# A six-layer residual network on one core: the scaled residual split over ScalarE and VectorE or GpSimd, half-bank results, and the table base on ScalarE

## The chip, the cores and the metric

The kernel runs on one core of a Trainium2 chip. The metric is the device time in microseconds (us). Engines are named as in the profile: PE is TensorE, PEld its weight loads, DVE VectorE, ACT ScalarE, POOL GpSimd, SP SyncE. Each engine works through its own queue in order and waits for the others by semaphores.

## What is computed

Four sequences of 512 tokens of 128 features, fp32, go through six residual layers:

```python
x = x + 0.5 * _L0_ffn_ref(_layernorm(x), L0_ffn_weight)          # x @ sign(weight).T
x = x + _L0_attn_ref(_layernorm(x), log_A_real, log_A_imag, B_w, C_w, D_w)   # complex diagonal recurrence over time
x = x + 0.5 * _L0_ffn_ref(_layernorm(x), L0_ffn_weight)
x = x + 0.5 * _L1_ffn_ref(_layernorm(x), ...)                    # mixture of 8 experts, top 2, relu squared, plus a shared expert
x = x + _L1_attn_ref(_layernorm(x), Wq, Wk, Wv, Wo)              # linear attention, phi = elu + 1, 16 heads
x = x + 0.5 * _L1_ffn_ref(_layernorm(x), ...)
```

The recurrence per state is `nr = A_re*hr - A_im*hi + br; ni = A_re*hi + A_im*hr + bi`, with `A_re, A_im` from the two logarithms `log_A`. An expert computes `square(relu(x @ up.T)) @ down.T`, its input weighted by the score; the hidden width is 176.

## The kernel before

Layers are numbered 0 to 5; batches 0 to 3 are the four sequences. Each batch has its own tiles in SBUF: `x`, of 128 partitions by 4 token tiles (`NT`) by 128 features, `xn` for the normalised form, `xT` for the transposed one, `work` for everything between. PSUM has eight banks of 512 fp32 columns.

The unit of work is a step, keyed by batch, name and layer. A layer norm is `stats` (four `bn_stats` on VectorE), `moments` (four `bn_aggr`), `root` (two or four small GpSimd instructions with a power), `normalise` (four pieces of 128 columns, on ScalarE, VectorE or GpSimd), `turn` (four transposes on TensorE) and `evacuate` (PSUM to `xT`). Layers 0 and 2, the feed-forwards, have no `normalise`: they transpose `x` itself, multiply by sign weights from which the mean has been taken out, and the reciprocal deviation comes in at the end. There the step `residual` is four VectorE instructions, one per token tile:

```python
last = nc.vector.scalar_tensor_tensor(out=x[b][:, t, :], in0=y[:, P * t:P * (t + 1)],
                                      scalar=rstd[b][:, 2, t:t + 1], in1=x[b][:, t, :],
                                      op0=ALU.mult, op1=ALU.add)
```

In the other layers `residual` is one addition of 512 columns out of PSUM.

Layer 1, the recurrence, turns it into a real one by rotating with a table: `ssm_in` (two products), `ssm_rotate` (times `rot`), `ssm_sum`, `ssm_scan`, `ssm_back` (two), `ssm_out` (the `D` product of `xT`, then two parts). `rot` holds the powers of a unit complex number for 512 positions. A few dozen VectorE instructions on single columns (`tmp`) give its first value and `decay`; then nine doublings, of three instructions each, fill it, with a renormalisation (`unit`, four instructions) at levels 4 and 8. No rotation can start before the last doubling.

A mixture layer, 3 and 5, has `shared_up` (one product of 512 columns, and the 48 remaining hidden features with the 8 gate logits as two products of 64 output rows), `shared_relu`, `shared_square`, `gate`, `gate_exp`, thirteen `top2` steps on VectorE, and `low` (`xT` to bf16). Then for each of four token tiles the eleven 128-column units of the experts: `up` in three parts (4, 4 and 3 units), `weigh` (relu and weight, from PSUM to bf16 on VectorE), `hidden_turn` (transposes), `square` (ScalarE, out of PSUM) and `down`, all into one bank `y`. Step `down` 0 is the shared expert: four products of 128 columns, and two of 256 whose weights are padded with zeros so that both token tiles of a pair stand in the upper and the lower 64 partitions.

The order of each engine's queue comes from `plan()`, at build time. It walks through time with a table of costs per step, and each time takes, for the engine that can start first, the step of highest rank among those that can start within `LOOK`. A rank is the length of the way to the end plus numbers per name (`BOOST`), name and layer (`FINE`) and batch and layer (`STAGGER`). Steps with several possible engines go where they would end first, plus `RESERVE`. Where TensorE would stand for over 1 us, `plan()` puts `warm` products in, whose results nobody reads. A bank is taken by a step that `fills` it and is free after the one that `takes` it.

## Time and profile before

| | |
|---|---|
| median of three runs | 179.09 us (178.63 to 179.1) |
| the profiled execution | 178.71 us, span 176.8 us |
| busy, share of the span | PE 163.1 (92%), DVE 154.4 (87%), ACT 95.5 (54%), POOL 79.3 (45%) |
| instructions | 4213 |
| moved by DMA | 4.91 MB |
| mean granted clock of TensorE | 0.99 of full |

The span runs from the first to the last instruction of the profiled execution; the time of that execution is a little longer. An fp32 product shows as two records in the trace, so `x8` of such a line is four products. A timeline row merges neighbours of a kind. The duration of a TensorE record contains the way through the pipeline; what a product costs in a full queue is the distance of starts, which the chain of waits shows.

### The profile page before, as it was taken

The page shows a single profiled execution, that of the slowest core. Times are in us where ns is not written, and L with a number is a line of the kernel's source. Part 1 is how long each engine was busy: PE and PEld are TensorE (multiplying, and loading weights), DVE is VectorE, ACT ScalarE, POOL GpSimd, SP SyncE. Part 2 cuts the span into 40 slices and gives each one's busy share as a digit, 9 for nine tenths or more (in the row PEclk, how much of TensorE's full clock was granted, in tenths as well). Part 3 has the DMA queues.
Part 4 walks back from the last instruction along what each step waited for, and adds up shares of the span by engine and source line. Part 5 has one row for each costly group of instructions (what it writes and reads, how often), then busy time and mean ns, then how long its engine had stood idle before and what let it go on. Part 6 is the DMA issues. An engine that isn't in the chain of part 4 may idle for free.

```text
span 176.8 us, 4213 instructions
## 1 busy us (share of the span) xinstructions
PE 163.1 (92%) x1418; PEld 124.1 (70%) x1418; DVE 154.4 (87%) x573; ACT 95.5 (54%) x169; POOL 79.3 (45%) x154
## 2 busy tenths in 40 slices
PE   6997487969998999999999999999999999999992
PEld 2582245757857569857778786977868786788891
DVE  0599999799999989999989988869599999997952
ACT  3354415041735675069984916683638736884470
POOL 2064586887888843633000071763954292110000
PEclk9999889999999999999999999999999999999999
DMA  5980000000000000000000000000000002000023
GB/s 149 324 339 6 0 0 0 4 0 2 2 4 2 0 0 6 0 4 0 4 0 0 6 0 0 4 0 0 4 0 2 4 0 59 4 0 4 3 61 119
DMA packets 5252, 4.91 MB, mean 28 GB/s; under 512 B 368, under 2 KB 4592, under 8 KB 5232
## 3 DMA queue, kind: packets, MB, share of 16 engines
q1 hardware_dynamic: 5088, 4.43, 7.5%
q10 hardware_dynamic: 144, 0.22, 0.6%
q8 instruction: 12, 0.20, 0.5%
q14 instruction: 8, 0.07, 0.1%
HBM read 3.60 MB, written 1.05 MB: 26 GB/s over the span
## 4 chain that ended last, share of the span: by engine, by line
PE 85%; DVE 7%; ACT 3%; issue 2%; POOL 1%; DVEq 0%; POOLq 0%
PE bank L681 12%; PE bank L710 11%; PE bank L664 10%; PE bank L583 6%; PE bank L630 5%; PE bank L617 5%; PE bank L702 4%; PE bank L729 4%; PE bank L649 4%; PE bank L705 4%; PE bank L608 3%; PE bank L592 3%; PE bank L752 2%; PE bank L653 2%; PE bank L767 2%
## 5 line engine op out<-in xcount | busy, mean ns | idle before, releaser
L1184 DVE SCALAR_TENSOR_TENSOR work<-bank,picked 128x512 bf16<-128x512 f32 (+1 forms) x96 | 55.1, 638 | 2.0 <-PE bank L664 1.6
L841 ACT ACTIVATE work<-bank 128x1024 bf16<-128x1024 bf16 x32 | 32.1, 1020 | 9.5 <-PE bank L681 9.4
L815 ACT ACTIVATE xT<-bank 128x512 f32<-128x512 f32 x24 | 14.1, 597 | 41.2 <-PE bank L583 41.2
L681 PE MATMUL bank<-ident_b,work 128*128 128x128 bf16 x352 | 26.7, 219 | 0.2 <-DVE work L1184 0.2
L681 PEld LDWEIGHTS bank<-ident_b,work 128*128 128x128 bf16 x352 | 21.7, 97 | 7.2 <-issue 3.9
L914 POOL TENSOR_SCALAR rstd<-moments 128x4 f32<-128x4 f32 x24 | 6.2, 257 | 44.7 <-DVE moments L1077 43.8
L664 PE MATMUL bank<-up_w,xl 128*128 128x512 bf16 (+1 forms) x96 | 25.9, 362 | 0.1
L710 PE MATMUL bank<-down_w,work 128*128 128x128 bf16 x352 | 24.3, 219 | 0.0
L710 PEld LDWEIGHTS bank<-down_w,work 128*128 128x128 bf16 x352 | 21.7, 98 | 2.8
L1072 DVE BATCH_NORM_STATS2 stats<-x 128x6 f32<-128x128 f32 x96 | 22.8, 278 | 0.5 <-DMA x<-in_u 0.4
L931 POOL TENSOR_TENSOR work<-work 128x512 f32<-128x512 f32 (+1 forms) x13 | 10.9, 842 | 16.2 <-PE bank L640 9.4
L921 POOL TENSOR_TENSOR rstd<-rstd,neg_half 128x4 f32<-128x4 f32 x16 | 16.9, 1056 | 1.3
L958 POOL TENSOR_SCALAR xn<-x,rstd 128x128 f32<-128x128 f32 x32 | 14.2, 458 | 0.7
L844 ACT ACTIVATE work<-bank 128x768 bf16<-128x768 bf16 x16 | 13.0, 813 | 2.5 <-PE bank L681 2.2
L1098 DVE TENSOR_TENSOR x<-x,bank 128x512 f32<-128x512 f32 x16 | 10.8, 680 | 2.7 <-PE bank L710 2.4
L583 PE MATMUL bank<-pack_first,xn 128*128 128x128 f32 x64 | 9.7, 274 | 2.9 <-ACT xn L809 2.9
L809 ACT ACTIVATE xn<-x,rstd 128x128 f32<-128x128 f32 x24 | 9.9, 483 | 4.5 <-POOL rstd L923 4.4
L664 PEld LDWEIGHTS bank<-up_w,xl 128*128 128x128 bf16 x96 | 8.5, 97 | 5.1 <-issue 0.8
L617 PE MATMUL bank<-xT,pack_ssm 128*128 128x512 f32 x16 | 9.4, 717 | 2.3 <-ACT xT L815 2.3
L830 ACT ACTIVATE work<-bank 128x512 f32<-128x512 f32 x8 | 4.8, 597 | 10.2 <-PE bank L649 10.1
L583 PEld LDWEIGHTS bank<-pack_first,xn 128*128 128x128 f32 x64 | 7.3, 141 | 4.0 <-issue 3.5
L592 PE MATMUL bank<-ones_b,mean_b 128*128 128x512 bf16 x26 | 8.8, 476 | 1.4 <-POOL mean_b L899 1.4
(119 smaller groups left out, 307.1 us busy)
## 6 DMA issues: line engine op xcount, KB each, us to landing
x<-in_u SPq DMA_DIRECT2D x4, 256.0 KB, 4.8
out<-x SPq DMA_DIRECT2D x4, 256.0 KB, 2.3
pack_up<-in_up SPq DMA_DIRECT2D x1, 704.0 KB, 7.2
pack_down<-in_down SPq DMA_DIRECT2D x1, 704.0 KB, 8.6
pack_ssm<-in_ssm SPq DMA_DIRECT2D x1, 320.0 KB, 5.6
pack_moe<-in_moe SPq DMA_DIRECT2D x1, 293.0 KB, 7.4
pack_attention<-in_attention SPq DMA_DIRECT2D x1, 256.0 KB, 8.5
pack_first<-in_first ACTq DMA_DIRECT2D x1, 216.0 KB, 3.0
```

What stands on the lines that cost most here:

```text
L583: last = nc.tensor.transpose(y[:, P * t:P * (t + 1)], source[:, t, :], ident)
L592: last = nc.tensor.matmul(y[:], mean_b[:], ones_b[:], start=True, stop=True)
L617: filled(nc.tensor.matmul(y[:], b_w[:, i, :], xT[b][:], start=True, stop=True), b, "bu", n, i)
L664: filled(nc.tensor.matmul(y[:, 0:last - first], xl[b][:, P * t:P * (t + 1)], up_w[:, first:last], start=True, stop=True), b, "up", n, t, j)
L681: last = nc.tensor.transpose(y[:, P * k:P * (k + 1)], hid[b][:, t, P * u:P * (u + 1)], ident_b[:])
L710: last = nc.tensor.matmul(y[:, P * t:P * (t + 1)], hidT[b][:, t, u, :], down_w[:, u, :], start=False, stop=(k == NT and u == UNITS - 1), s ...
L815: release(nc.scalar.activation(xT[b][:], y[:], ACT.Copy), b, "xT", n)
L841: ins = nc.scalar.activation(hidT[b][:, g, 0:E, :], y.rearrange("p (u c) -> p u c", u=E), ACT.Square)
L921: step[b].done(nc.gpsimd.tensor_tensor(r[:, 2, :], r[:, 0, :], neg_half[:], ALU.pow))
L958: last = nc.gpsimd.tensor_scalar(xn[b][:, t, :], x[b][:, t, :], rstd[b][:, 2, t:t + 1], rstd[b][:, 3, t:t + 1], ALU.mult, ALU.add)
L1072: nc.vector.bn_stats(stats[b][:, t, :], x[b][:, t, :]).then_inc(stats_done[b], 1)
L1184: release(nc.vector.scalar_tensor_tensor(out=h, in0=u, scalar=0.0, in1=weights, op0=ALU.max, op1=ALU.mult), b, "up", n, t, j)
```

## The change

Eight things change together.

1. **Feed-forward residual.** The four VectorE instructions become `prescale`, four ScalarE activations with the reciprocal deviation as scale, out of PSUM into `tile[8]` of `work`, and `join`, one addition of 512 columns in SBUF, by VectorE or GpSimd.
2. **Half-bank results.** A mixture's `down` fills two banks, token tiles 0 and 1 in one, 2 and 3 in the other; `residual_half` adds each as soon as it is full, and `store` sends the halves of the output apart. `shared_down`'s weights lose their zero half, and its last two products of 256 columns over 128 rows become four of 128 columns over 64 rows, alternating between rows 0 to 63 and 64 to 127.
3. **Some weighings off VectorE.** For units 0 to 3 of token tiles 0, 1 and 2 (`GROWN`) ScalarE takes relu out of PSUM into a new fp32 tile (`grow`), and GpSimd or VectorE multiplies by the weights (`weigh_grown`). Their `up` no longer waits for `top2`.
4. **The table base on ScalarE.** `table_base` is ten activations on single columns; VectorE keeps `table_bound` and `table_first`, ten instructions. The table's doublings stand in seven runs, and the second renormalisation (level 8) is gone.
5. **Sign weights.** `Sign` on ScalarE and one VectorE instruction take the place of four.
6. **`normalise` in halves** of two pieces each, planned apart.
7. **The table of ranks** (`STAGGER`, `BOOST`, `FINE`, now per batch, and `RESERVE`, `LOOK`) is new, and with it the order on all engines.
8. `setup` steps no longer outrank all others.

```diff
-LOOK = 0.06
-STAGGER = [[2.62, 2.25, 2.15, 2.34, 1.72, 1.94, 2.16],
...
+LOOK = 0.04
+STAGGER = [[-78.5, -439.06, -276.49, -190.12, 183.42, -207.88, -144.51],
...
+GROWN = ((0, 0), (1, 0), (2, 0))
...
-        add("residual", n, {VECTOR: Cost(1.03, 1.12)}, [("ffn", n), ("root", n)], takes=[("y", n)])
+        add("prescale", n, act(1.3), [("ffn", n), ("root", n)], takes=[("y", n)])
+        add("join", n, JOIN, [("prescale", n)])
...
+                if (t, j) in GROWN:
+                    add("grow", (n, t, j), act(0.6), [("up", (n, t, j))], takes=[("up", n, t, j)])
+                    add("weigh_grown", (n, t, j), WEIGH_GROWN, [("grow", (n, t, j)), ("top2", (n, TOP2_STEPS - 1))])
...
-        residual(n, ("down", (n, NT)))
+        for h in range(2):
+            add("residual_half", (n, h), vec(0.42), [("down", (n, 2 + 2 * h))], takes=[("y", n, h)])
...
+                    for t in range(NT // 2):
                         cols = slice(P * t, P * (t + 1))
-                        nc.tensor.matmul(y[:, cols], shid[b][:, 0, cols], sdown_w[:, 0, :], start=(t == 0), stop=False,
-                                         skip_group_check=True)
-                    for t in range(NT // 2):
-                        nc.tensor.matmul(y_half[:, t], shared_squared(b, 1)[:, P * t:P * (t + 1)], sdown_w[:, 1:3, :],
-                                         start=False, stop=False, skip_group_check=True)
...
+                        for h, y in enumerate(halves):
+                            rows = slice(HALF * h, HALF * (h + 1))
+                            nc.tensor.matmul(y[:, cols], shared_squared(b, 1)[rows, cols], sdown_w[rows, 1, :],
+                                             start=False, stop=False, skip_group_check=True)
...
+            def prescale(b, n):
+
+                y = read(act, b, "y", n)
+                act.wait_ge(rstd_done[b], n + 1)
+                for t in range(NT):
+                    cols = slice(P * t, P * (t + 1))
+                    last = nc.scalar.activation(tile[b][:, 8, cols], y[:, cols], ACT.Copy, scale=rstd[b][:, 2, t:t + 1])
+                release(last, b, "y", n)
...
+            def join(b, n):
+                taken(pool, b, "y", n)
+                flat = x[b][:].rearrange("p t d -> p (t d)")
+                nc.gpsimd.tensor_tensor(flat, flat, tile[b][:, 8, :], ALU.add).then_inc(done["join"][POOL][b], 1)
...
+            def grow(b, arg):
+
+                n, t, j = arg
+                y = read(act, b, "up", n, t, j)
+                release(nc.scalar.activation(grown[b][:, GROWN.index((t, j)), :], y[:], ACT.Relu), b, "up", n, t, j)
...
+                nc.gpsimd.tensor_tensor(h, g, weights, ALU.mult).then_inc(done["weigh_grown"][POOL][b], 1)
```

The new plan puts six of the eight joins and all 24 `weigh_grown` on GpSimd. Of `normalise`'s pieces 38 instead of 24 are on ScalarE, 26 instead of 32 on GpSimd, none instead of 8 on VectorE.

VectorE's queue after `x0`'s first feed-forward, before the change. The row with `bank4` is `x0`'s residual of layer 0; L994, L1038 and L1042 are the table's base, L1009 and L1010 a doubling, L1072 `bn_stats`.

```order
L1092 SCALAR_TENSOR_TENSOR x0<-bank4,rstd0,x0 128x128 x4
L994 TENSOR_SCALAR tmp<-tmp 128x1
L1072 BN_STATS stats0<-x0 128x6
L994 TENSOR_SCALAR tmp<-tmp 128x1
L1072 BN_STATS stats0<-x0 128x6
L1038 TENSOR_TENSOR tmp<-tmp 128x1
L1092 SCALAR_TENSOR_TENSOR x2<-bank7,rstd2,x2 128x128 x4
L994 TENSOR_SCALAR tmp<-tmp 128x1 x2
L994 TENSOR_SCALAR rot<-tmp 128x1
L1072 BN_STATS stats0<-x0 128x6
```

The same place after the change; L1194 is the join of `x0`, L1131 `table_first`, L1108 to L1111 the first doubling, L1175 `bn_aggr`:

```order
L1175 BN_AGGR moments2<-stats2 128x2 x4
L1170 BN_STATS stats3<-x3 128x6 x3
L1194 TENSOR_TENSOR x0<-x0,work0 128x512
L1131 TENSOR_SCALAR tmp<-tmp 128x1 x3
L1131 TENSOR_SCALAR rot<-tmp 128x1 x2
L1131 TENSOR_SCALAR decay<-tmp 128x1
L1170 BN_STATS stats0<-x0 128x6 x4
L1108 TENSOR_SCALAR rot_t<-rot 128x2
L1109 SCALAR_TENSOR_TENSOR rot<-rot,rot_t 128x1
L1111 SCALAR_TENSOR_TENSOR rot<-rot,rot_t 128x1
```

The residual of `x2` is gone from this queue (its join is on GpSimd), the join of `x0` stands behind the first statistics of `x3`, and steps of the table follow each other where `bn_stats` stood between them.

TensorE's queue around the shared expert's `down` of `x0` in layer 3, before the change (L630 `ssm_out`, L640 `gate`, L702 and L705 the shared `down`, L583 a turn):

```order
L630 MATMUL bank1<-pack_ssm,work3 128x128 x4
L640 MATMUL bank2<-pack_first,work0 128x128 x2
L630 MATMUL bank1<-pack_ssm,work3 128x128 x4
L702 MATMUL bank5<-sdown_w,work0 128x128 x4
L705 MATMUL bank5<-sdown_w,work0 128x2x128 x2
L583 MATMUL bank3<-pack_first,x3 128x128 x4
```

And after it (L687 `ssm_out`, L721 `up`, L753 and L759 the shared `down`, L640 a turn):

```order
L721 MATMUL bank0<-up_w,xl0 128x512
L687 MATMUL bank3<-pack_ssm,work3 128x128 x4
L721 MATMUL bank1<-up_w,xl0 128x512
L753 MATMUL bank5<-sdown_w,work0 128x128 x2
L753 MATMUL bank2<-sdown_w,work0 128x128 x2
L759 MATMUL bank5<-sdown_w,work0 128x128
L759 MATMUL bank2<-sdown_w,work0 128x128
L759 MATMUL bank5<-sdown_w,work0 128x128
L759 MATMUL bank2<-sdown_w,work0 128x128
L640 MATMUL bank4<-pack_first,x3 128x128 x4
```

The last two products have become four that alternate between two banks, and three `up` parts of `x0` now stand ahead of the end of layer 1.

ScalarE's queue in the first mixture, before (L815 evacuation of `xT`, L834 `low`, L830 `shared_relu`, L822 and L825 `gate_exp`, L854 `shared_square`, L809 `normalise`):

```order
L815 ACTIVATE xT0<-bank7 128x512
L834 ACTIVATE xl0<-xT0 128x512
L830 ACTIVATE work0<-bank6 128x512
L822 ACTIVATE bank2<-bank2 128x32
L825 ACTIVATE bank2<-bank2 128x32
L854 ACTIVATE work0<-work0 128x256
L809 ACTIVATE xn1<-x1,rstd1 128x128 x4
L815 ACTIVATE xT3<-bank3 128x512
```

And after (L910, L929, L925, L917 and L920, L955, L895 in the same order; L905 `prescale`, L935 `grow`):

```order
L910 ACTIVATE xT0<-bank1 128x512
L929 ACTIVATE xl0<-xT0 128x512
L905 ACTIVATE work2<-bank2,rstd2 128x128 x4
L925 ACTIVATE work0<-bank4 128x512
L955 ACTIVATE work0<-work0 128x256
L955 ACTIVATE work0<-work0 128x512
L917 ACTIVATE bank6<-bank6 128x32
L920 ACTIVATE bank6<-bank6 128x32
L935 ACTIVATE grown0<-bank7 128x512
L935 ACTIVATE grown0<-bank0 128x512
L895 ACTIVATE xn1<-x1,rstd1 128x128 x2
L935 ACTIVATE grown0<-bank1 128x512
```

A scaling now stands between `xT0`'s evacuation and the shared expert's relu, and three `grow`s stand around the normalisation of `x1`.

## Rows read from the trace of the kernel before

**Rows 1.** Page, part 1: each engine's busy us, share of the span, instructions.
```profile
PE 163.1 (92%) x1418; PEld 124.1 (70%) x1418; DVE 154.4 (87%) x573; ACT 95.5 (54%) x169; POOL 79.3 (45%) x154
```

**Rows 2.** Busy time by stage: stretch, its length, engines, granted clock, DMA.
```profile
6.99:54.00 47.01, 38.88 (x238) 28.00 (x235) 44.46 (x209) 18.10 (x36) 33.67 (x52) 0.96 0.13 49
54.00:173.40 119.40, 118.67 (x1168) 93.97 (x1168) 107.53 (x352) 75.55 (x131) 44.37 (x89) 1.00 0.02 6
...
20.00:30.00 10.00, 8.57 (x34) 5.10 (x34) 9.82 (x49) 2.72 (x7) 8.25 (x15) 0.83 0.00 0
```

**Rows 3.** Waits of TensorE, 54 to 173.4 us: total us, times, longest.
```profile
PE bank L630 <- DVE work L1123: 0.4, 1, 0.4
PE bank L752 <- issue: 0.2, 1, 0.2
```

**Rows 4.** Chain that ended last: start us, us, what.
```profile
15.00 0.30 DVE moments L1077 x4
...
17.39 1.66 ACT xn L809 x4
...
19.18 0.64 PE bank L583 x4
...
20.59 3.53 PE bank L617 x4
...
35.38 0.70 DVE x L1098
...
48.71 0.76 DVE stats L1072 x4
```

**Rows 5.** Timeline: start us, us, engine, line, operation, what released it.
```profile
26.58 0.48 DVE L1012 SCALAR_TENSOR_TENSOR rot<-rot,rot_t 128x256 f32<-128x256 f32 x1
...
28.37 1.13 DVE L1092 SCALAR_TENSOR_TENSOR x<-bank,rstd,x 128x128 f32<-128x128 f32 x4
29.42 0.68 DVE L1105 TENSOR_TENSOR work<-bank,rot 128x512 f32<-128x512 f32 x1
...
38.33 0.80 DVE L1110 TENSOR_TENSOR work<-work 128x512 f32<-128x512 f32 x1
...
9.46 1.04 POOL L917 TENSOR_TENSOR rstd<-rstd,neg_half 128x4 f32<-128x4 f32 x1
...
39.31 1.32 POOL L917 TENSOR_TENSOR rstd<-rstd,neg_half 128x4 f32<-128x4 f32 x1
...
54.01 1.16 PE L630 MATMUL bank<-pack_ssm,work 128*128 128x128 f32 x8 [0.36 <-DVE work L1123]
```

**Rows 6.** Groups by line and form: busy us, mean ns | idle before, releaser.
```profile
L1184 DVE SCALAR_TENSOR_TENSOR work<-bank,picked 128x512 bf16<-128x512 f32 x64 | 40.8, 683 | 1.7 <-PE bank L664 1.4
...
L815 ACT ACTIVATE xT<-bank 128x512 f32<-128x512 f32 x24 | 14.1, 597 | 41.2 <-PE bank L583 41.2
...
L1098 DVE TENSOR_TENSOR x<-x,bank 128x512 f32<-128x512 f32 x16 | 10.8, 680 | 2.7 <-PE bank L710 2.4
...
L940 POOL TENSOR_TENSOR work<-work 128x512 f32<-128x512 f32 x3 | 3.8, 1270 | 0.3 <-DVE work L1105 0.3
...
L876 ACT ACTIVATE work<-bank 128x256 f32<-128x256 f32 x8 | 3.1, 385 | 0.0
...
L1258 DVE TENSOR_TENSOR work<-bank,work 128x256 f32<-128x256 f32 x8 | 3.0, 414 | 0.0
...
L994 DVE TENSOR_SCALAR tmp<-tmp 128x1 f32<-128x1 f32 x16 | 2.5, 184 | 0.0
```

**Rows 7.** Chain again: `down` of the shared expert, then its narrow `up`.
```profile
55.17 0.89 PE bank L702 x8
56.06 0.87 PE bank L705 x4
...
58.77 0.58 PE bank L653 x4
```

**Rows 8.** Page, part 6: issue, KB each, us to landing.
```profile
out<-x SPq DMA_DIRECT2D x4, 256.0 KB, 2.3
```

More of the change, by code:

```diff
@@ L240, in steps @@
     moe(5)
-    add("store", 6, {SYNC: Cost(1.0)}, [("residual", 5)])
+    for h in range(2):
+        add("store", (6, h), {SYNC: Cost(0.6, 1.0)}, [("residual_half", (5, h))])
     return s
@@ L281, in plan @@
             todo[me] = (engines, fills, takes)
-            before[me] = [(None, "table", TABLE_STEPS - 1) if k[0] == "tables" else (b, *k) for k in after]
+            before[me] = [(None, "table", len(TABLE_RUNS) - 1) if k[0] == "tables" else (b, *k) for k in after]
             layer = layer_of[me] = key[1][0] if isinstance(key[1], tuple) else key[1]
-            rank[me] = way(key) - STAGGER[b][layer] + BOOST.get(key[0], 0.0) + FINE.get((key[0], layer), 0.0)
+            rank[me] = way(key) - STAGGER[b][layer] + BOOST.get(key[0], 0.0) + FINE.get((key[0], layer), LEVEL)[b]
     begin = {(b, *first): X_LOADED[b] for b in range(B) for first in [("turn", 0)] + [("stats", (0, t)) for t in range(NT)]}
@@ L396, in build @@
         for b, step, arg in order:
-            if step in ("normalise", "low", "shared_square", "ssm_back", "ssm_sum"):
+            if step in ("join", "normalise", "low", "weigh_grown", "shared_square", "ssm_back", "ssm_sum"):
                 engine = engine_of[b, step, arg]
@@ L579, in turn @@
                 else:
-                    made_by(pe, b, "normalise", n)
+                    for h in range(2):
+                        made_by(pe, b, "normalise", (n, h))
                 for t in range(NT):
@@ L688, in down @@
                     once(made["shared"], 1)
-                    y = fill(pe, b, "y", n)
+                    halves = [fill(pe, b, "y", n, h) for h in range(2)]
                     for i in range(2):
                         made_by(pe, b, "shared_square", (n, i))
-                else:
-                    once(made["down"], 1)
-                    y = bank[use[b, ("y", n)][0]]
-                    taken(pe, b, "hidden", n, k - 1)
-                    taken(pe, b, "hidden", n, NT + (k - 1) // 2)
@@ L715, in query @@
+                taken(pe, b, "hidden", n, NT + t // 2)
+                y = bank[use[b, ("y", n, t // 2)][0]]
+                for u in range(UNITS):
+                    last = nc.tensor.matmul(y[:, P * (t % 2):P * (t % 2 + 1)], hidT[b][:, t, u, :], down_w[:, u, :], start=False,
+                                            stop=(t % 2 == 1 and u == UNITS - 1), skip_group_check=True)
+                if t % 2:
+                    filled(last, b, "y", n, t // 2)
             def query(b, n):
```

375 lines of the change are left out of this document (221 added, 154 removed), and 3 rows, old and new, of the table FINE.

## The prediction

> **What bounds the kernel now.** I read the busy shares first: TensorE 92% and VectorE 87% of the span, ScalarE 54%, GpSimd 45% [rows 1]. Two engines that are nearly full can't be told apart by an average, so the stages come next. From 54.0 to 173.4 us TensorE is busy 118.67 of 119.40 us, while VectorE, at 107.53, is only close [rows 2]. Its list of waits in this stage begins with 0.4 us at the very start and goes on with 0.2 [rows 3]. So after 54 us the length is that of TensorE's stream, and a lighter VectorE buys next to nothing there.
>
> Before 54.0 it is the other way round. From 6.99 to 54.0 VectorE is busy 44.46 of 47.01 us [rows 2], and the chain of waits goes through it and what it feeds: the layer norm's statistics, GpSimd's root, ScalarE's normalisation, and TensorE only at 19.18; the complex table, whose last step ends at 27.1; the residual at 35.38; and at the end a product of VectorE's, for which TensorE waits until 54.01 [rows 4, 5]. What TensorE really has to do in that front I count from the steps that lie in it: 12 turns at 0.45, 7 feed-forwards, 11 `ssm_out` parts at 0.89, 8 `ssm_in` at 0.86, one `shared_up` and one gate, together 30 us of 47. The other 17 are idle, warm-up products, and a spell at a granted clock of 0.83 of full [rows 2], in which the two `ssm_in` of `x0` take 3.53 us [rows 4]. After 173.4 a residual of 0.68 [rows 6] and the store remain, 3.4 us in all.
>
> The profiled execution took 178.71 us, 1.91 more than its span of 176.8; the median of the runs is 179.09, 0.38 above the profiled one.
>
> **1. The front, VectorE's queue.** Removed: eight residuals of four pieces at 1.13 us, 1.05 in a queue (28.37 to 29.42) [rows 5], hence 8.4; three of four sign instructions, about 0.7; 13 small instructions of the table's base and the four of the second normalisation at level 8, at some 0.13 to 0.18 in a queue, 2.9 [rows 6]. Added: two of the eight joins, the others go to GpSimd; one more `ssm_sum`, one more `ssm_back`, one evacuation: 0.60 to 0.80 each, about 3.2 in all [rows 5, 6]. That is 8.8 us less on an engine that was full. Not all of it comes through, for two reasons. The table now stands in runs of steps that wait for each other, where before a `bn_stats` of 0.19 (four in 0.76 [rows 4]) stood between two of them; I put 0.2 us for each of 9 doublings, 1.8. And a residual becomes two stages: four pieces on ScalarE, then a join. A piece reads 128 columns of PSUM. By 0.597 for 512 columns and 0.385 for 256 it would be 0.28, by the scaled pieces of `normalise` (1.66 for four) 0.41 [rows 4, 6]; so 1.1 to 1.65, and I take 1.3. The join on GpSimd is a 512 addition, 1.27, on VectorE 0.68 [rows 6]. So 2.0 to 2.6 replace 1.13.
>
> Now the same as a walk. The first residual: `x0`'s root ends at about 10.3, against 10.5 [rows 5], its scaling at 11.6, but VectorE reaches the join only at about 12.4, behind twelve `bn_stats`, two `bn_aggr` and the table's four bound instructions, and ends it at 13.1. Six chained table instructions (1.1), four `bn_stats` and two doublings follow, so `moments0` of layer 1 ends at 16.5 instead of 15.3 [rows 4], the root (2.0) at 18.4, and the turn of `xn0` starts at **20.4 instead of 19.18**, 1.2 later. This doesn't decide, since `x0` waits for the table anyway.
>
> The table: from 16.5 the doublings 4 to 256, the one normalisation and four `bn_stats` and two groups of `bn_aggr` between them sum to 8.2, by the distances at which the same kinds of instructions stand between 16 and 27 us now, plus 0.2 for each chained pair. It is complete at **24.7 instead of 27.1**, 2.4 earlier, and both rotations of `x0` can follow at once (`ssm_in` of `x0` ends by about 24.2). From there to 54 us VectorE sheds four more residuals (4.2) and takes one join, one sum and one product (2.0): 2.2 more. The longer path of a residual (0.9 to 1.5) is paid where TensorE waits for one, at 35.4 and around 50; I take 1.0 once. So TensorE reaches its closed stretch 2.4 + 2.2 - 1.0 = **3.6 us earlier**. Ends: 0, if the two stages cost all that the table gives, and 8 at the other, where all that VectorE sheds comes through, still inside the 17 us.
>
> What covers the rest of the edits: ScalarE gets 10 tiny table instructions and the sign of the weights ahead of its first evacuation, and the scaling of layers 0 and 2 later. Both fall in its front, busy 18.10 us of 47 [rows 2], so I cost them at nothing; each 0.1 us by which the table part outlasts the first turn is paid once.
>
> **2. `down` of the shared expert.** Two products of 256 columns over 128 rows (four records, 0.87) become four of 128 columns over 64 rows each, alternately in the upper and the lower half of the array [rows 7]. If the halves run in turn, eight records take 0.89 as `sdown_w`'s first product does, and nothing is gained. If they run together, 0.45. The nearest row is `shared_up`'s narrow half, two products that share the array by columns: four records in 0.58 where four of the same width take 0.87 [rows 7]. By that the new form takes about 0.59, and 8 times 0.28 are 2.2; I take **2.4 us**, all on TensorE's closed stream. The ends are 0 and 3.4. Against it speaks that the new form still loads weights of the full width for every product, where the narrow half loads 64 columns.
>
> The Trainium skill, TensorEngine Tiling (Array Packing), Key Properties, says that different tiles can load weights and multiply in parallel, but that a change of the tiling mode drains the engine. By its first half the sum would have 3.4 here, by a full drain on either side near 0; no run so far shows the row form.
>
> **3. The mixture's rest.** 24 of the 64 wide weighings leave VectorE: 16.4 us less there (0.683 each), 14.3 more on ScalarE (24 evacuations at 0.597) and up to 30 more on GpSimd (at up to 1.27, as its additions) [rows 6]. TensorE's work is the same, and it is what bounds this stage: **0**. The cover is ScalarE, 75.55 busy of 119.4, which comes to about 97 with 14 more normalisation pieces, and GpSimd, 44.37, which comes to about 72 [rows 2]. VectorE then has 24 us in hand. Halved residuals cost VectorE 8 times (2 x 0.42 - 0.68) = 1.3 and take a second bank.
>
> **4. The tail.** The last addition is 256 columns, 0.41 instead of 0.68 [rows 6], and the last store half as large, a tenth or two of 2.3 [rows 8]: **-0.4**.
>
> Sum: 176.8 - 3.6 - 2.4 - 0.4 = 170.4, plus 1.91 gives 172.3 for a profiled execution, plus 0.38 gives **172.7**.
>
> **The rivals.**
> *The front gives nearly all that VectorE sheds.* For it: VectorE is full there. Against it: chained steps. 8 instead of 3.6 is 168.3; about 169.3 with half of the difference. Chance 0.17.
> *The pairs run in turn.* 172.7 + 2.4 = 175.1. Chance 0.09.
> *GpSimd and VectorE get in each other's way.* At 38.33 VectorE's addition of two SBUF tiles took 0.80 instead of 0.68, and the root that GpSimd began just behind it 1.32 instead of 1.04 [rows 5, 6]. Six joins of 1.27 on GpSimd lie in the front; if one in two holds up VectorE for its whole length, where VectorE sets the pace, that is 3.8: 176.5. Chance 0.07. The Trainium skill, SBUF — State Buffer, Summary: rules for kernel authors, has the second of two such instructions wait until the first is through, which by itself speaks for this case; the trace agrees in that both were stretched.
> *Banks.* Two result banks per `down` leave six of eight to the rest; a TensorE wait of 0.5 us for each of the 8 `down`s is 4: 176.7. Chance 0.06.
> *ScalarE becomes the wait of the closed stretch, and the kernel is slower.* It takes its queue in order; an evacuation of `xT` or a `square` now stands behind a `grow` of 0.6 or a scaling of 1.3, and TensorE waits for both. 8 mixtures with three `grow`s each are 24 such places at 0.6, 14.4 us; it decides from the point where 6.4, somewhat under half, is exposed. With 8 exposed: 180.7. Against it: a third of ScalarE stays idle, and eight banks hold other work. Chance 0.07.
> *The new order gives back what it takes*, 178.6 to 179.6: 0.04.
> *My forecast*, 171 to 174.4: 0.50.
>
> **Numbers.** A difference under 0.3% (0.54 us) can't be told from none. Faster: 0.50 + 0.17 + 0.09 + 0.07 + 0.06 = 0.89; same 0.04; slower 0.07. A range of 168.5 to 176.5 holds the forecast, the pairs in turn, half of the contention and nearly all of the better front, some 0.8.
>
> **What would show it.** TensorE's closed stretch begins near 50 us, and the same step (`down` of `x0`'s shared part) ends near 53 instead of 56.9. The table's last step ends near 24.7, the turn of `xn0` begins near 20.4. The eight records over 64 rows take 0.55 to 0.60. VectorE's busy time falls from 154 to about 130, ScalarE's rises to about 130, GpSimd's to about 107. Wrong would be: waits of TensorE for a `grow` or an evacuation after 60 us, or the first closed stretch beginning at 54 as before.

## The result, and the profile after

| | before | after |
|---|---|---|
| median of 20 runs each | 178.98 us (178.23 to 179.68) | 179.01 us (177.17 to 180.14) |
| ratio of the undisturbed runs, 95% interval | 1 | 0.9933 [0.9913, 0.9952] |
| profiled execution, span | 178.71, 176.8 us | 180.0, 178.2 us |

I had forecast 172.7 us, 3.6% less. The median didn't move, and the ratio gives 0.7% at best. The changed kernel's 20 runs fall into two groups, ten at 177.2 to 178.2 us with a mean clock of 0.998 to 1.0 and ten at 179.9 to 180.1 with 0.979 to 0.981; the ratio is that of the first group, and the profiled run is of the second.

The busy shares (page, part 1; to be held against [rows 1]), the engines' shares of the chain that ended last (page, part 4), and the stages (stretch, length, busy us of PE, PEld, DVE, ACT, POOL, granted clock; against [rows 2]):

```profile
PE 164.9 (93%) x1453; PEld 124.4 (70%) x1453; DVE 138.3 (78%) x502; ACT 124.6 (70%) x255; POOL 103.0 (58%) x170
...
PE 69%; POOL 13%; DVE 9%; ACT 4%; issue 3%; DVEq 0%; POOLq 0%
```
```profile
6.99:54.00 47.01, 39.90 (x235) 28.17 (x234) 41.26 (x166) 25.99 (x65) 35.04 (x47) 0.93 0.12 46
20.00:30.00 10.00, 9.09 (x34) 5.55 (x35) 7.99 (x35) 3.94 (x10) 5.22 (x9) 0.66 0.00 1
58.00:175.40 117.40, 115.47 (x1173) 90.53 (x1173) 93.29 (x323) 90.83 (x167) 63.73 (x105) 1.00 0.03 8
```

The shift of work took place: VectorE has 16.1 us less, ScalarE 29.1 and GpSimd 23.7 more. But in the front VectorE's 44.46 became only 41.26, and GpSimd, with 1% of the chain before, holds 13% of it. The chain of waits between the table and TensorE's closed stretch shows where (start, us, what):

```profile
18.20 1.66 ACT xn L895 x4
19.99 0.73 PE bank L640 x4
...
21.48 2.04 PE bank L687 x8
23.52 3.43 PE bank L674 x4
27.04 0.70 DVE work L1207
27.88 1.26 POOL work L1053
29.42 1.01 POOL rstd L1020
30.51 1.38 POOL rstd L1022
32.16 0.87 POOL work L1059
33.16 1.26 POOL work L1053
34.51 1.20 POOL rstd L1015
36.09 1.05 POOL rstd L1022
37.41 2.28 POOL work L1059 x2
39.77 0.56 POOL rstd L1015
40.41 1.91 POOL rstd L1018
42.32 1.25 POOL work L1059
43.63 1.28 POOL x L1048
```

From 27.88 to 44.9 us every link is GpSimd's: sums and back-rotations of the recurrence, the roots of the layer norms, and at the end a join (L1048). Its own timeline shows that some of these are longer than they need be (start, us, engine, line, operation):

```profile
29.42 1.00 POOL L1020 TENSOR_SCALAR rstd<-moments 128x4 f32<-128x4 f32 x1
...
34.51 1.20 POOL L1015 TENSOR_SCALAR rstd<-moments 128x4 f32<-128x4 f32 x1
35.78 0.23 POOL L1020 TENSOR_SCALAR rstd<-moments 128x4 f32<-128x4 f32 x1
36.09 1.04 POOL L1022 TENSOR_TENSOR rstd<-rstd,neg_half 128x4 f32<-128x4 f32 x1
...
40.41 1.91 POOL L1018 TENSOR_TENSOR rstd<-rstd,neg_half 128x4 f32<-128x4 f32 x1
```

And VectorE's timeline shows what stood beside them:

```profile
18.11 1.29 DVE L1102 TENSOR_SCALAR rot<-rot,tmp 128x2 f32<-128x2 f32 x1
...
24.28 0.48 DVE L1111 SCALAR_TENSOR_TENSOR rot<-rot,rot_t 128x256 f32<-128x256 f32 x1
...
29.18 1.22 DVE L1218 TENSOR_TENSOR_SCAN work<-decay,work 128x512 f32<-128x512 f32 x1 [0.44 <-POOL work L1053]
...
34.45 1.22 DVE L1218 TENSOR_TENSOR_SCAN work<-decay,work 128x512 f32<-128x512 f32 x1 [0.47 <-POOL work L1053]
...
40.27 1.23 DVE L1218 TENSOR_TENSOR_SCAN work<-decay,work 128x512 f32<-128x512 f32 x1
```

A GpSimd instruction of 4 columns takes 0.23 us alone, and 1.00 or 1.20 when VectorE's scan of 1.22 begins just before it; a root's power (L1018), 1.04 alone, took 1.91 beside the third scan. The reverse is at 18.11: a VectorE instruction of 2 columns took 1.29 us, as long as the join (1.26) that GpSimd ran from 18.11 to 19.37.

Three marks cut the run into parts that can be compared between kernels: the end of `x0`'s shared `down` in layer 3 (timeline, TensorE), the start of the last addition (timeline, VectorE), and the end of the span. Up to the first mark TensorE does the same steps in both kernels, but for warm-up products and three `up`s, which the new order puts ahead of it. The rows of the kernel before, then of the changed one:

```profile
55.90 1.03 PE L705 MATMUL bank<-sdown_w,work 128*128 128x256 f32 x4
...
173.38 0.69 DVE L1098 TENSOR_TENSOR x<-x,bank 128x512 f32<-128x512 f32 x1 [0.60 <-PE bank L710]
```
```profile
57.26 0.72 PE L759 MATMUL bank<-sdown_w,work 64*128 64x128 f32 x8
...
175.44 0.42 DVE L1200 TENSOR_TENSOR x<-x,bank 128x256 f32<-128x256 f32 x1 [0.19 <-PE bank L768]
```

Before, the marks are 56.93 and 173.38; after, 57.98 and 175.44. So the front is 1.0 longer instead of 3.6 shorter, the middle (between the first two marks) 117.5 instead of 116.5, the tail 2.8 instead of 3.4.

### The profile page after: what moved, and what is told of

It is laid out like the page before. It is cut to its first block, busy times and chain, and to the rows that moved or that the text cites. A ratio compares the mean times of both kernels' runs of the same rounds, so it can differ in the third digit from the quotient of the medians.

```text
span 178.2 us, 4322 instructions
## 1 busy us (share of the span) xinstructions
PE 164.9 (93%) x1453; PEld 124.4 (70%) x1453; DVE 138.3 (78%) x502; ACT 124.6 (70%) x255; POOL 103.0 (58%) x170
## 3 DMA queue, kind: packets, MB, share of 16 engines
HBM read 3.54 MB, written 1.05 MB: 26 GB/s over the span
## 4 chain that ended last, share of the span: by engine, by line
PE 69%; POOL 13%; DVE 9%; ACT 4%; issue 3%; DVEq 0%; POOLq 0%
PE bank L741 11%; PE bank L768 10%; PE bank L721 9%; PE bank L706 5%; PE bank L640 4%; PE bank L753 4%; POOL rstd L1022 4%; PE bank L787 3%; PE bank L759 3%; ACT xn L895 3%; DVE stats L1170 3%; PE bank L710 3%; PE bank L649 2%; POOL work L1059 2%; PE bank L687 2%
## 5 line engine op out<-in xcount | busy, mean ns | idle before, releaser
L1286 DVE SCALAR_TENSOR_TENSOR work<-bank,picked 128x512 bf16<-128x512 f32 (+1 forms) x72 | 41.3, 622 | 5.6 <-PE bank L721 5.3
L1043 POOL TENSOR_TENSOR work<-grown,picked 128x512 bf16<-128x512 f32 x24 | 24.5, 1040 | 25.2 <-ACT grown L935 13.4
L721 PE MATMUL bank<-up_w,xl 128*128 128x512 bf16 (+1 forms) x96 | 26.2, 362 | 0.0
L741 PE MATMUL bank<-ident_b,work 128*128 128x128 bf16 x352 | 25.5, 219 | 0.8 <-DVE work L1286 0.6
L895 ACT ACTIVATE xn<-x,rstd 128x128 f32<-128x128 f32 x38 | 15.8, 486 | 12.6 <-POOL rstd L1024 12.6
L1015 POOL TENSOR_SCALAR rstd<-moments 128x4 f32<-128x4 f32 x24 | 7.6, 316 | 26.9 <-DVE moments L1175 26.1
L910 ACT ACTIVATE xT<-bank 128x512 f32<-128x512 f32 x23 | 13.7, 599 | 8.5 <-PE bank L640 8.4
L935 ACT ACTIVATE grown<-bank 128x512 f32<-128x512 f32 x24 | 13.3, 610 | 1.7 <-PE bank L721 1.7
L640 PE MATMUL bank<-pack_first,xn 128*128 128x128 f32 x64 | 9.7, 277 | 4.0 <-ACT xn L895 3.8
L1200 DVE TENSOR_TENSOR x<-x,bank 128x256 f32<-128x256 f32 x16 | 6.6, 415 | 7.4 <-PE bank L768 7.3
L905 ACT ACTIVATE work<-bank,rstd 128x128 f32<-128x128 f32 x32 | 9.2, 379 | 4.5 <-POOL rstd L1018 4.5
L640 PEld LDWEIGHTS bank<-pack_first,xn 128*128 128x128 f32 x64 | 7.2, 142 | 6.4 <-issue 6.0
L721 PEld LDWEIGHTS bank<-up_w,xl 128*128 128x128 bf16 x96 | 8.6, 98 | 4.2 <-DVE work L1286 1.1
L1071 POOL TENSOR_SCALAR xn<-x,rstd 128x128 f32<-128x128 f32 x26 | 11.3, 449 | 0.0
L649 PE MATMUL bank<-ones_b,mean_b 128*128 128x512 bf16 x27 | 9.6, 482 | 1.4 <-POOL mean_b L1000 1.4
```

The costliest lines, as they stand in the source:

```text
L640: last = nc.tensor.transpose(y[:, P * t:P * (t + 1)], source[:, t, :], ident)
L721: filled(nc.tensor.matmul(y[:, 0:last - first], xl[b][:, P * t:P * (t + 1)], up_w[:, first:last], start=True, stop=True), b, "up", n, t, j)
L741: last = nc.tensor.transpose(y[:, P * k:P * (k + 1)], hid[b][:, t, P * u:P * (u + 1)], ident_b[:])
L895: last = nc.scalar.activation(xn[b][:, t, :], x[b][:, t, :], ACT.Identity, scale=rstd[b][:, 2, t:t + 1], bias=rstd[b][:, 3, t:t + 1])
L910: release(nc.scalar.activation(xT[b][:], y[:], ACT.Copy), b, "xT", n)
L935: release(nc.scalar.activation(grown[b][:, GROWN.index((t, j)), :], y[:], ACT.Relu), b, "up", n, t, j)
```

## The experiments

**The clock first.** At 20 to 30 us the granted clock was 0.66: for most of it TensorE had the lower of its two levels, 1.2 GHz, after it had stood idle 1.96 us before the turn of `xn0` and 0.78 before the next product. There `ssm_out`'s `D` product took 2.04 us for eight records where 0.89 is usual (chain, 54.00), and the two `ssm_in` 3.43. In the warmed kernel eight more `warm` products stand ahead of that turn; the kernel before gets eleven more (`11 * (i == 3)`) at its own gap, in the same function.

```diff
                 i, products = arg
+                products += 8 * (i == 4)
```

> The changed kernel with 8 more warm-up products of 512 columns ahead of the first normalised turn, so that TensorE works until about 19.75 us instead of 18.0. Clock theory: the granted clock of 0.66 in 20 to 30 us, in which x0's D product takes 2.04 us and its two ssm_in 3.43, is set off by the idle 2 us before; then it stays at full, x0's ssm_in end near 24.4 instead of 26.7, and every run takes 177.2 to 178.1 us, which half of the runs took already. Rival, the clock falls for another reason (the two steps of the clock come whatever TensorE does before): half of the runs stay at 180.

> The kernel before with 11 more warm-up products at the same place, up to about 18.96 us. Clock theory: x0's two ssm_in, 3.53 us in the trace of before, take 1.9; but its rotation waits for the table until 27.1 anyway, so x0 gains nothing and the whole 0 to 0.5 us (178.5 to 179.0). If TensorE's stream counted there too, 1.7 less, 177.3.

Both were then run once more, side by side:

> The kernel before with eleven warm products added, once more, on the same chip as the changed kernel with its eight. The first time the two stood at ratios of 0.9928 and 0.9952 with intervals that overlap. If the change is worth nothing once both clocks are kept up, they stay within 0.3% of each other here too; by the parts of my forecast the changed kernel would be 3% faster.

> The changed kernel with its eight warm products, once more, beside the kernel before with its eleven. Expected: 177.8 to 178.3, within 0.3% of the other.

| | median | ratio to before | front | middle | tail | span |
|---|---|---|---|---|---|---|
| before | 178.98 | 1 | 56.93 | 116.45 | 3.4 | 176.8 |
| after | 179.01 | 0.9933 [0.9913, 0.9952] | 57.98 | 117.46 | 2.8 | 178.2 |
| before, warmed | 177.25 | 0.9928 [0.9901, 0.9956] | 55.24 | 116.60 | 3.5 | 175.3 |
| the same again | 178.21 | 0.9948 [0.9927, 0.9969] | 56.52 | 116.43 | 3.5 | 176.4 |
| after, warmed | 178.2 | 0.9952 [0.993, 0.9974] | 56.43 | 117.47 | 2.7 | 176.6 |
| the same again | 177.96 | 0.9948 [0.9926, 0.9971] | 56.02 | 117.40 | 2.8 | 176.2 |

The clock was 1.0 in all four warmed profiles and the group at 180 us is gone. Side by side on one chip the two warmed kernels stand at the same ratio, 0.9948; the first time the kernel before was even ahead, 0.9928 to 0.9952, with intervals that overlap. So **at full clock the change is worth nothing that can be measured**: the difference of two such ratios is known to some 0.3%, 0.5 us, where the forecast was 6.3. The kernel before with eleven more warm products is as fast as the changed one with eight more. For it the expectation (0 to 0.5 us of gain) missed: it won 0.5 to 0.7%. The changed kernel's first group was at full clock without the extra products, so they give it only the end of the second. The front of one and the same kernel differs by up to 1.3 us between executions (55.24 and 56.52); the middle only by 0.2. Differences in the front under that are read from medians and ratios only. All that follows is measured against the changed kernel, warmed: about 178.1, middle 117.4.

**Two-stage residual and contention.** First the scan alone, over 32 of 512 columns:

```diff
-                nc.vector.tensor_tensor_scan(tile[b][:, 3, :], decay[:].broadcast_to([P, T]), tile[b][:, 2, :],
+                nc.vector.tensor_tensor_scan(tile[b][:, 3, 0:32], decay[:].broadcast_to([P, 32]), tile[b][:, 2, 0:32],
```

> As after_warm, but ssm_scan runs over 32 of its 512 columns (the rest of its result is zero), 0.2 instead of 1.23 us. In after_warm four GpSimd instructions of 0.23 to 1.04 us that meet a scan or another VectorE instruction with two SBUF operands take 1.00, 1.20, 1.38 and 1.91. Contention theory: those that met a scan fall back to 0.23 and 1.04, GpSimd's queue from 26 to 45 us shortens by 2.5 to 3, and the front ends 2 to 3 us earlier. If the scan's own length on VectorE is what counts, GpSimd's instructions stay long or the gain is under 1 us.

177.23 us, ratio 0.9902 [0.9867, 0.9936]. The root beside the second scan is back at its own length, where the changed kernel, warmed, had 1.20 for the same first row:

```profile
33.05 0.24 POOL L1018 TENSOR_SCALAR rstd<-moments 128x4 f32<-128x4 f32 x1
33.37 0.23 POOL L1023 TENSOR_SCALAR rstd<-moments 128x4 f32<-128x4 f32 x1
33.68 1.04 POOL L1025 TENSOR_TENSOR rstd<-rstd,neg_half 128x4 f32<-128x4 f32 x1
```

The power beside the third scan is back from 1.91 to 1.04 too; beside the first, 1.00 fell only to 0.65 and 1.38 to 1.33. So the stretching is real, and the scan causes about 2.2 of the 3.0 us by which these four instructions were too long. But a gain of 2 to 3 us was expected, and the run won 0.9. That holds the scan's own shortening too (1.0 us of each sequence's latency), so it is an upper bound for this contention. Next, the two stages made short where they stand (16 of 128 columns per scaled piece, 16 of 512 per join, on VectorE too), and GpSimd's six joins (32 of 512) together with the scan:

```diff
-                    last = nc.scalar.activation(tile[b][:, 8, cols], y[:, cols], ACT.Copy, scale=rstd[b][:, 2, t:t + 1])
+                    cols = slice(cols.start, cols.start + 16)
+                    last = nc.scalar.activation(tile[b][:, 8, cols], y[:, cols], ACT.Copy, scale=rstd[b][:, 2, t:t + 1])
...
-                nc.gpsimd.tensor_tensor(flat, flat, tile[b][:, 8, :], ALU.add)
+                nc.gpsimd.tensor_tensor(flat[:, 0:16], flat[:, 0:16], tile[b][:, 8, 0:16], ALU.add)
```

> The changed kernel with the eight warm products added; both stages of the feed-forward residual are made as short as they go at a fixed order: ScalarE scales 16 of 128 columns per piece, the join adds 16 of 512 columns, so most of this residual is left out. It measures what the two stages cost at their places: the prediction had them at 2.0 to 2.6 each and 1.0 at the end. Theory A (GpSimd's queue is the front's bound, with the joins of 1.27 in it and what they stretch on VectorE): the shared down of x0 ends 1.5 us or more earlier than 56.4 and the run takes 176.7 or less. Rival B (the stages lie beside the layer norms' latencies, or what follows takes the gain back): within 0.5 us of 178.2.

> The changed kernel with the eight warm products added; the six joins on GpSimd add 32 of 512 columns and the scan runs over 32 of 512, so the two operations that meet in the front and stretch each other are both nearly gone (most of the residual and of the recurrence is left out). The scan alone gave 0.97 us of the median. If the rest of the front's loss is the same contention seen from the joins, this gives another 1 us: 176.2 or less, and the shared down of x0 ends at 54.7 or earlier. If the front is bound by TensorE and the recurrence's own latency once the collisions are gone, it stays at 177.0 to 177.4.

176.2 us, 0.9855 [0.9827, 0.9882], and 176.43, 0.9855 [0.9827, 0.9883]; the front ends at 54.29 and 53.81, the middle stays at 117.4 in both. The groups of the first show by how much the stages shrank (busy us, mean ns; the changed kernel has 9.2 for the 32 pieces and 7.6 for the six joins):

```profile
L907 ACT ACTIVATE work<-bank,rstd 128x16 f32<-128x16 f32 x32 | 6.2, 281 | 4.6 <-POOL rstd L1020 3.1 <-PE bank L666 1.5
...
L1050 POOL TENSOR_TENSOR x<-x,work 128x16 f32<-128x16 f32 x6 | 1.3, 216 | 0.0
```

Each residual's path is 0.37 + 1.05 = 1.4 us shorter, and the run **1.9 us** by the medians, 1.7 by the ratios; the middle takes nothing of it back. Joins and scan together are worth no more than the stages alone. Both runs shorten the path and empty GpSimd's queue at once, so they don't tell the one from the other.

Two runs put the residual on VectorE. In the first the six GpSimd joins stand in VectorE's queue right ahead of the statistics that read them; in the second the one-stage residual is back, all eight of them, each placed by the plan's own times, and ScalarE's scaling is gone:

```diff
+    for me in [k for k in PLAN[POOL] if k[1] == "join"]:
+        PLAN[POOL].remove(me)
+        PLAN[VECTOR].insert(PLAN[VECTOR].index((me[0], "stats", (me[2] + 1, 0))), me)
+        engine_of[me] = VECTOR
```

> As after_warm, but the six joins that GpSimd does go to VectorE, each just ahead of the first statistics that need it; nothing else moves. Theory that GpSimd's queue sets the front (the chain runs through it alone from 26.4 to 45 us, and its join at 18.2 held VectorE's 0.2 us renormalisation for 1.31): the table ends 1 us earlier, the queue is shorter by two joins, x0's shared down in layer 3 ends at 54 to 55 instead of 56.4, and the whole 1 to 2 us less than after_warm's 178.2. Rival, the front is VectorE's as before: six times 0.67 more in its queue, 178 to 180.

> The changed kernel with the eight warm products added, and part 1 of the change undone at a fixed order: the feed-forward residual is again four VectorE instructions out of PSUM (1.13 us), ScalarE's scaling is gone, and the six joins of GpSimd are gone; every other step keeps its place. Theory A (the front of the changed kernel hangs on GpSimd's queue and on VectorE and GpSimd stretching each other, and the two-stage residual brings that about): the join of 1.27 and its collisions go, the shared down of x0 ends about 1 us earlier, near 55.4 instead of 56.4, and the run takes 177.2 to 177.8 against 178.2. Rival B (VectorE is what bounds the front, so six residuals of 1.13 back on it cost as much as my forecast credited for taking them off): 3 to 4 us slower, 181 to 182.

181.07 us, 1.0103 [1.0062, 1.0143], and 187.1, 1.0458 [1.0426, 1.049]: both expectations of a gain missed. In the first the table ended 0.6 to 1 us earlier (VectorE's 2-column instruction was back at 0.23), yet the front ended at 56.79 and the middle took 118.55. So the joins' place in GpSimd's queue, taken alone, isn't what holds the front. In the second, whose clock fell to 0.97 on the mean, VectorE stood at the head of its queue for results that weren't there yet (waits of VectorE: total, times, longest; L1215 is `residual_half`, L1206 the restored residual):

```profile
DVE x L1215 <- PE bank L779: 7.3, 5, 4.1
...
DVE bank L1272 <- ACT bank L931: 4.4, 5, 2.3
...
DVE x L1206 <- PE bank L676: 3.3, 1, 3.3
```

Several steps' waits changed together, so this run says nothing on the price of the one-stage residual; it says that a step inserted into a queue by planned times can cost more than what it saves.

**The shared `down`.** Back to 128 rows with zeros, in the same places and banks:

```diff
-                            rows = slice(HALF * h, HALF * (h + 1))
-                            nc.tensor.matmul(y[:, cols], shared_squared(b, 1)[rows, cols], sdown_w[rows, 1, :],
+                            nc.tensor.matmul(y[:, cols], shared_squared(b, 1)[:, cols], sdown_w[:, 1 + h, :],
```

> As after_warm, but the shared expert's last four products read all 128 rows against weights padded with zeros, instead of 64 rows in turn from the upper and the lower half. Same order, same columns. If the halves run together (L759, 0.65 us for eight records) this costs 0.24 us for each of 8, 1.9 us on a full TensorE: about 179.6 against 177.7. If TensorE is no longer what bounds the changed kernel from 57 us on, less than 1 us.

178.78 us, 0.9999 [0.9981, 1.0018], so 0.5% slower than the changed kernel, warmed, where 1.9 us were expected if the halves run together; middle 118.07, 0.67 more for the seven `down`s in it. TensorE's timeline around `x0`'s, padded, then of the changed kernel, warmed:

```profile
54.54 1.05 PE L754 MATMUL bank<-sdown_w,work 128*128 128x128 f32 x8
55.43 1.06 PE L759 MATMUL bank<-sdown_w,work 128*128 128x128 f32 x8
56.32 0.60 PE L640 MATMUL bank<-pack_first,x 128*128 128x128 f32 x4
```
```profile
54.33 1.05 PE L754 MATMUL bank<-sdown_w,work 128*128 128x128 f32 x8
55.31 0.71 PE L760 MATMUL bank<-sdown_w,work 64*128 64x128 f32 x8
55.96 0.66 PE L640 MATMUL bank<-pack_first,x 128*128 128x128 f32 x4
```

By the distances of starts, eight records over 64 rows take 0.65 instead of 0.89. But the full-height group ahead takes 0.98 instead of 0.89, and the turn behind 0.66 instead of 0.60. (The turn's figures are durations, since a short gap follows it in both.) Of 0.24 us, 0.15 goes at the two borders; 0.09 for each `down` is left, and 7 x 0.09 = 0.63 fits the 0.67 that the middle shows.

The Trainium skill, TensorEngine Tiling (Array Packing), Key Properties, has a change of the tiling mode drain the engine. The trace agrees in that both borders cost, 0.09 and 0.06 us here.

**What bounds the middle.** Four runs take work off one engine each, with every wait in place, all on the changed kernel, warmed: ScalarE's `grow` to 32 of 512 columns; GpSimd's 24 `weigh_grown` to a fill of 0.5 us; VectorE's 72 `weigh` to a fill; ScalarE's `normalise` from layer 3 on to 16 of 128 columns. All leave out the named part of the computation. Their edits are of one line, as in the third:

```diff
-                release(nc.vector.scalar_tensor_tensor(out=h, in0=u, scalar=0.0, in1=weights, op0=ALU.max, op1=ALU.mult),
-                        b, "up", n, t, j)
+                release(nc.vector.memset(h, 0.0), b, "up", n, t, j)
```

> As after_warm, but each of the 24 grow steps on ScalarE evacuates 32 of its 512 columns (the rest of the tile is zero from the start, so most of these units leave the result). Each takes about 0.2 instead of 0.61 us, 10 us less on ScalarE, all in the mixtures, same order. Theory that ScalarE's queue has become the wait of the closed stretch (busy 9.9 of 10 us in 60 to 70, on the chain at 72.9): 2 to 4 us faster, 174 to 176. Theory that it is TensorE or VectorE: within 0.6 us of after_warm.

> As after_warm, but each of the 24 multiplications on GpSimd (1.04 us) is a fill of the same columns with zeros (some 0.5 us, no SBUF read), so the grown units leave the result. 12 us less on GpSimd, all in the mixtures. Theory that GpSimd bounds the closed stretch too: 1.5 to 4 us faster than after_warm. Theory that it is the order of the queues and chains of small steps (layer norm, top2) there: within 0.6 us.

> The changed kernel with the eight warm products added; VectorE's 64 remaining weighings (40 of 512 columns, 24 of 384) become fills with zero, so that the experts' contribution is left out, while every wait and every release stays. It asks what bounds the part from 57 us on, where the changed kernel should have won 1.9 us by its narrow products and did not. Theory A (TensorE's own stream, with its waits for VectorE only passing ones): the page showed 1.2 us of waits for the weighings, so the run ends 1 to 1.5 us earlier, 176.7 to 177.2. Rival B (VectorE's queue and the latencies through it hold TensorE back by more than its list of waits tells): 3 us or more earlier, 175.2 or less.

> The changed kernel with the eight warm products added; from layer 3 on ScalarE normalises 16 of the 128 features of each token tile and leaves the others as layer 1 wrote them, so four pieces take about 0.8 us instead of 1.66. If the wait of TensorE behind a layer norm (statistics, GpSimd's root, ScalarE's normalisation, the turn) is what loses the closed stretch its time, the run ends 1.5 us or more earlier, at 176.7 or less. If these chains lie beside other work of TensorE, it ends within 0.5 us of 178.2.

| | median | ratio to before | front | middle |
|---|---|---|---|---|
| `grow` short | 178.31 | 0.9965 [0.9945, 0.9985] | 55.86 | 117.39 |
| `weigh_grown` short | 177.76 | 0.9929 [0.9907, 0.9951] | 55.42 | 117.40 |
| `weigh` short | 177.35 | 0.9919 [0.989, 0.9947] | 56.13 | 116.83 |
| `normalise` short | 177.68 | 0.9935 [0.9912, 0.9957] | 56.31 | 117.25 |

(The third text counts 64 weighings; the profile has 72, 40 of 512 columns and 32 of 384.) With 9.4 us less for ScalarE's `grow`s (3.9 instead of 13.3) or 12.5 less for GpSimd's products (12.0 instead of 24.5) the middle stays where it was, 117.39 and 117.40 against 117.4 to 117.47. VectorE's weighings cost 0.6, which is the wait that TensorE's list shows for the same line, the list to be held against [rows 3]. The last run says little: its 22 pieces of 16 columns still took 0.39 us each instead of 0.49, where 0.2 was expected, so it took only 2 us off and won 0.2 of the middle. What the layer norm's chain costs there stays open. The waits of TensorE in the changed kernel from 58 us on (total, times, longest):

```profile
PE bank L818 <- DVE work L1367: 0.6, 1, 0.6
PE bank L741 <- DVE work L1286: 0.6, 2, 0.3
PE bank L810 <- issue: 0.2, 1, 0.2
PE bank L640 <- ACT xn L895: 0.2, 1, 0.2
```

**Parts of the change on the kernel before, warmed.** Half-bank results and narrow pairs, re-planned with the ranks of before; and the last layer's residual and store in halves, all else in place, the first half not before the bank is full.

```diff
-        add("down", (n, 0), pe(1.75), [("shared_square", (n, 0)), ("shared_square", (n, 1))], fills=[("y", n)])
+        add("down", (n, 0), pe(1.55), [("shared_square", (n, 0)), ("shared_square", (n, 1))], fills=[("y", n, 0), ("y", n, 1)])
```
```diff
+                if n == 5:
+                    for h in range(2):
+                        half = x[b][:, 2 * h:2 * h + 2, :].rearrange("p t d -> p (t d)")
+                        ins = nc.vector.tensor_tensor(half, half, y[:, T // 2 * h:T // 2 * (h + 1)], ALU.add)
```

> before_warm with one part of the change alone: half-bank results (two banks for a down, residual_half, stores in halves) and the four products over 64 rows; its order is planned anew with the ranks of before, and the front stays as it was. TensorE is full there, so by its rows 8 times 0.24 for the row pairs and 0.5 to 0.8 for the tail: 177.25 - 2.5 = 174.7. If banks are short, each wait of TensorE for one takes some of it back: 175 to 177.

> The kernel before with its eleven warm products added, and one part of the change: the last layer's residual is added and stored in two halves, the first addition not before the whole bank is full. Nothing else moves. The last addition and the last store are half as large: 0.84 of additions instead of 0.68, but a last store of 128 KB instead of 256 KB. By the tails measured so far (3.4 us before, 2.7 to 2.8 after) it should take 176.8 to 177.0 against 177.25; if the gain of the tail came from the earlier first half alone, it stays within 0.1 us of 177.25.

185.16 us, 1.0345 [1.031, 1.0381], where 174.7 was expected; and 177.86, 0.9934 [0.9904, 0.9964], the same as without it. In the first TensorE's front is as it was (it ends at 56.58), and all 8 us are lost in the middle (124.6). TensorE's list there has only 4.0 us of waits, 2.1 of them for VectorE's weighings; in 0.7 of these the step (`up`, `shared_up`, a turn) needs nothing of the weighing but its bank. The new plan and the two banks per `down` came together in this run, so it doesn't tell which of them costs the 8 us; it shows that the part isn't worth anything under the ranks of before. In the second the tail is 3.2 instead of 3.5, too little for the medians; the changed kernel's 2.7 needs the first half to be added while `down` still runs.

## Why the prediction was wrong

**The front, -3.6: this is the step that failed.** Its first half held. The turn of `xn0` was forecast at 20.4 and began at 19.99; the table at 24.7 and it ended at 24.76. In the profiled run the `ssm_in` of `x0` came late at the low clock, and the second rotation began at 27.04, where the table of before ended at 27.1. With the clock kept up both rotations of `x0` did follow at once, from 24.93 on. What failed is the next step: that this lead of 2.4 and 2.2 of lighter VectorE queue, less 1.0 for the longer residual, reach TensorE's closed stretch. The four scans of the recurrence, `x0` to `x3`, began at 30.02, 35.99, 39.66 and 49.38 before, and at 27.65, 32.98, 38.80 and 49.60 in the changed kernel, warmed: the lead is 2.4, 3.0, 0.9, and then -0.2 us.

Of the lead, 2.1 us go between the second and the third scan, and the traces show the new order there. Before, `x2` is turned second, and its `ssm_in` begins at 26.65 (the first row). In the changed kernel, warmed, it comes third: on GpSimd its root stands behind `x0`'s `ssm_sum`, is stretched by the first scan, and ends at 30.63, and its `ssm_in` begins at 34.84 (the rows behind; timelines of GpSimd and TensorE).

```profile
26.65 1.96 PE L617 MATMUL bank<-xT,pack_ssm 128*128 128x512 f32 x4 [0.78 <-ACT xT L815]
```
```profile
30.43 0.20 POOL L1025 TENSOR_TENSOR rstd<-rstd 128x4 f32<-128x4 f32 x1
...
34.84 1.88 PE L675 MATMUL bank<-xT,pack_ssm 128*128 128x512 f32 x4
```

This is read from the traces; no run changed that order alone. I had priced the joins as a longer path, 1.0 us once, and had no term for GpSimd's own queue in the front, where it carries each root and six of the eight joins, nor for the order of the sequences. The two stages are 1.15 + 1.27 - 1.13 = 1.3 longer than the old one, and a path shorter by 1.4 gave 1.9 at the end; by the same ratio they cost about 1.8 where I took 1.0 (an estimate, since the run with the one-stage residual was spoilt by its order). None of it stands in the list as a wait of TensorE for a join. The credit of 2.2 for VectorE's lighter queue after the table didn't come: in the warmed kernel the chain goes through GpSimd from 26.35 to 43.44 us, not through VectorE. But the run with the joins off GpSimd wasn't faster, so that GpSimd's queue is the cause is in part argued: shown are the stages' 1.9 and the scan's 0.9 at most, and these overlap. At full clock the front is 0 shorter, and it holds three `up`s (0.22 each) that stood behind it before, so about 0.7 is hidden in it.

**The shared pairs, -2.4.** The size was wrong: 0.65 for eight records was near my 0.59, but I costed the new form alone and not its borders. Eight times 0.09 is 0.7. (My own row gave 8 x 0.28 = 2.2, which I had rounded up to 2.4.)

**The mixture's rest, 0.** The step that ScalarE and GpSimd are cover held, as far as it was tried: taking `grow` or `weigh_grown` off them changed nothing. But the stage wasn't neutral. With three `up`s (0.65) and 0.65 of shared `down` less to do, it takes 0.9 more, so 2.2 are lost; 0.6 of it are VectorE's waits. TensorE's busy time from 57 to 172 us is 112.21 of 115 in the changed kernel and 113.31 in the one before, both warmed, so about half of the 2.2 is idle time; the lists of waits have 1.8 against 1.1 us and show 0.7 of it. **Where the other 1.6 goes isn't settled**: the layer norms' chains and a new order of TensorE's own products are candidates, and neither was tried apart.

**The tail, -0.4**, measured -0.6 to -0.8.

**The busy times** (VectorE 130, ScalarE 130, GpSimd 107 forecast; 138, 125, 103 measured) missed for VectorE. I took 16.4 off for 24 weighings, but instructions of a full queue overlap, and their group fell from 40.8 to 26.2, by 14.6; another was stretched by 1.06, at 18.11. These are 3 of the 8; the rest isn't accounted for. ScalarE's scaling took 9.2 / 8 = 1.15 for four pieces, inside my 1.1 to 1.65.

**The rivals.** The pair of GpSimd and VectorE getting in each other's way was named, with 176.5 and 0.07. It occurred, but not as priced: I had looked for VectorE being held up by joins, 3.8 us, while most of the stretching ran the other way, through GpSimd's roots, and the run with short scans won 0.9 at most. The Trainium skill, SBUF — State Buffer, Summary: rules for kernel authors, has the second of two such instructions (VectorE's with two inputs in SBUF, GpSimd's reading SBUF) wait until the first is through; the trace agrees, as the roots of 29.42 and 34.51 end at 30.42 and 35.71, with the scans' ends at 30.40 and 35.67. ScalarE's `grow`s as the wait of the closed stretch, the slower side, are refuted by `grow` short. Banks don't show among the changed kernel's waits; the run with half-bank results alone leaves them open. *The new order gives back what it takes* had 0.04 and 178.6 to 179.6, and is the description that fits best: 2.2 us are lost in the middle, and the front hands over none of the 2.4 by which the table is earlier. The clock wasn't among the rivals, though [rows 2] showed 0.83 in the very place where I shifted the work.

## What to carry to other kernels

Work taken off a full engine is worth only what the next queue lets through: before crediting it, walk the chain for each sequence, not only the first, and through the engine that receives the work, with the small instructions that already stand there. Price a new form of product together with the products on either side of it. When parts of a change come with a new order, run the old kernel with only its clock mended first: here that alone gave all that the change had given.

## What the runs showed of the hardware

A GpSimd instruction of 4 columns rose from 0.23 to 1.00 and 1.20 us beside a VectorE scan of 1.22, and one of VectorE on 2 columns from 0.23 to 1.29 beside a GpSimd addition of 1.26. With the scan cut to 32 columns the 1.20 was 0.24 again. Products over 64 rows in alternation took 0.65 us for eight records, against 0.89 over 128 rows, and slowed the full-height groups on both sides by 0.09 and 0.06. An idle gap of 1.96 us and one of 0.78 stood ahead of the stretch at a granted clock of 0.66; eight more products in the first of them kept it at 1.0 in both profiles.
